# An attention and MLP block on one core: four pieces of work in other slots, and another order of V, launches and split tasks within a slot

## The diff under test

In slot 10 MEAN2_0 goes ahead of VAR1_0. W2_2 goes from slot 30 to slot 29. The second launch of slot 24 goes to slot 25. The upper part of QK5 (`k_hi`) is made by VectorE and not by ScalarE. In every slot TensorE does V ahead of the first launch, and in a slot with a second launch at its end the whole split task is done ahead of that launch.

```diff
--- before.py
+++ after.py
@@ -40,18 +40,18 @@
 
 SCHEDULE = {
     0: ["V0"], 1: ["SUM3"], 2: ["V1"], 3: ["MEAN1_0", "MEAN1_1"], 4: ["O0"], 5: ["O1"], 6: ["O2"], 7: ["V2"],
-    8: ["O3"], 9: ["SUM0"], 10: ["VAR1_0", "MEAN2_0"], 11: ["MEAN2_1", "VAR1_1"], 12: ["V3"], 13: ["QK0", "NM1"], 14: ["QK1"],
+    8: ["O3"], 9: ["SUM0"], 10: ["MEAN2_0", "VAR1_0"], 11: ["MEAN2_1", "VAR1_1"], 12: ["V3"], 13: ["QK0", "NM1"], 14: ["QK1"],
     15: ["QK2"], 16: ["VAR2_0"], 17: ["SUM1"], 18: ["VAR2_1"], 19: ["W1_0"], 20: ["W1_1"], 21: ["W1_2"],
     22: ["W1_3"], 23: ["QK3", "QK4"], 24: ["QK5", "QK6"], 25: ["SUM2"], 26: ["W2_0"], 27: ["QK7"], 28: ["W2_1"],
-    30: ["W2_2", "NM0"], 31: ["W2_3"],
+    29: ["W2_2"], 30: ["NM0"], 31: ["W2_3"],
 }
 
-TWO_LAUNCHES = (0, 2, 5, 7, 8, 13, 18, 21, 24, 27, 29)
-FIRST_TWO_LAUNCHES = (0, 2, 4, 5, 7, 8, 9, 10, 13, 18, 21, 24, 27, 29)
+TWO_LAUNCHES = (0, 2, 5, 7, 8, 13, 18, 21, 25, 27, 29)
+FIRST_TWO_LAUNCHES = (0, 2, 4, 5, 7, 8, 9, 10, 13, 18, 21, 25, 27, 29)
 SECOND_AT_END = set(TWO_LAUNCHES)
 
 AFTER_EXP = {11: ["z_hi0"], 13: ["z_hi1"], 5: ["square1_0"], 6: ["square1_1"], 12: ["square2_0"], 14: ["square2_1"]}
-READ_AFTER = {"QK5": 2, "QK6": 3}
+READ_AFTER = {"QK6": 3}
 PAIR_SUMS = {0: [("mean", 1, 0), ("mean", 1, 1)],
              8: [("square", 1, 0), ("square", 1, 1), ("mean", 2, 0), ("mean", 2, 1)],
              12: [("square", 2, 0)], 16: [("square", 2, 1)]}
@@ -59,7 +59,7 @@
 NORMALISE_FIRST = {11}
 Z_LO = {11: 0, 12: 1}
 GELU = {23}
-DVE_HI = {3, 4}
+DVE_HI = {3, 4, 5}
 JOINS = {13: 1, 30: 0}
 
 TAIL = ["SUM3", "O0", "O1", "O2", "MEAN2_0", "O3", "MEAN2_1", "VAR2_0", "VAR2_1"] + [
@@ -1016,17 +1016,13 @@
                     launches = slot_launches(b, s)
                     split = (aux_parts(task, b, image_of(task, b)) for task in names[:1 - sums])
                     split = next(split, iter(()))
-                    after_two = (s - 1) % SLOTS in (FIRST_TWO_LAUNCHES if is_first(b) else TWO_LAUNCHES)
                     after_gelu = s - 1 in GELU
                     for j in (0, 1):
                         if has(b, "attend"):
                             scores_for_exp(b, s, j)
-                    if after_two:
-                        late_times_v(b, par, s)
+                    late_times_v(b, par, s)
                     for n, i in launches[:1]:
                         scores_for_max(n, n % 2, i)
-                    if not after_two:
-                        late_times_v(b, par, s)
                     if after_gelu:
                         for _ in split:
                             pass
@@ -1044,6 +1040,9 @@
                     if has(b, "attend"):
                         scores_for_exp(b, s, 3)
                     if s in SECOND_AT_END:
+                        if launches[1:]:
+                            for _ in split:
+                                pass
                         for n, i in launches[1:]:
                             scores_for_max(n, n % 2, i)
                     for _ in split:
```

## What the kernel has to compute

```python
res = layernorm(x_tok, norm_w, norm_b)               # [B, T, 256]
q, k, v = (einsum('bsc,hcd->bshd', res, W) + b ...)  # 8 heads of 32
attn = softmax(einsum('bshd,bthd->bhst', q, k) / 16)
o = einsum('bshd,hdc->bsc', einsum('bhst,bthd->bshd', attn, v), O_W) + O_b + x_tok
m = layernorm(o, ln2_w, ln2_b)
out = gelu(m @ W1.T + b1) @ W2.T + b2 + o
```

## The kernel as it stood

| | |
|---|---|
| median of three runs | 2295.06 us (2293.22 to 2295.22) |
| profiled execution | 2289.65 us, span 2287.6 us |
| mean granted TensorE clock | 0.986 |
| TensorE (PE) busy | 2166.3 us, 95% |
| VectorE (DVE) busy | 1715.4 us, 75% |
| ScalarE (ACT) busy | 1533.9 us, 67% |
| GpSimd (POOL) busy | 1843.4 us, 81% |
| chain that ended last | PE 75%, ACT 10%, DVE 10%, issue 4% |
| TensorE waiting for DVE maxima before a launch | 40.7 us in 73 waits |
| TensorE waiting for exponentials | 33.0 us in 68 waits |

### Profiler output for the unedited kernel

One profiled execution on the slowest core, in us unless ns is written; L12 is line 12 of the kernel. 1 busy time (PEld: TensorE's weight loads), 2 busy tenths in 40 slices (PEclk: granted clock), 3 DMA queues, 4 the chain that ended last, 5 costly groups with the idle time before them and its releaser, 6 DMA issues.

```text
span 2287.6 us, 32502 instructions
## 1 busy us (share of the span) xinstructions
PE 2166.3 (95%) x12240; PEld 732.6 (32%) x12240; DVE 1715.4 (75%) x1516; ACT 1533.9 (67%) x2619; POOL 1843.4 (81%) x552
## 2 busy tenths in 40 slices
PE   6788999999999999999999999999999999998988
PEld 3322333333333333323333333333333333332222
DVE  6777777777777777777777777777777777776745
ACT  3466776767677676766767677676766767666663
POOL 3578979989897998979889897998989799787820
PEclk8799999999999999999999999999999999999999
DMA  4101112111111211111121111211111120111100
GB/s 107 32 22 45 38 38 65 47 55 30 38 56 47 65 42 45 44 38 56 47 64 30 43 42 47 65 47 51 34 38 56 47 65 20 46 47 37 56 1 37
DMA packets 66009, 104.64 MB, mean 46 GB/s; under 512 B 23872, under 2 KB 24640, under 8 KB 65856
## 3 DMA queue, kind: packets, MB, share of 16 engines
q1 hardware_dynamic: 65856, 102.57, 15.9%
HBM read 35.14 MB, written 16.78 MB: 23 GB/s over the span
## 4 chain that ended last, share of the span: by engine, by line
PE 75%; ACT 10%; DVE 10%; issue 4%; POOL 1%; SPq 0%; DMA 0%; ACTq 0%; DVEq 0%; POOLq 0%
PE scores_pv L842 34%; PE aux_ps L842 32%; PE scores_q L842 9%; DVE maxima L689 6%; ACT expo L594 4%; ACT pair_sum L513 1%; ACT hidden L599 1%; DVE x L670 1%; ACT L639 1%; ACT L599 1%; DVE z L661 1%; POOL exp_sum L379 1%; ACT hidden L506 1%; DVE y L718 1%; DVE attended L713 0%
## 5 line engine op out<-in xcount | busy, mean ns | idle before, releaser
L594 ACT ACTIVATE expo<-scores_pv 128x512 f32<-128x512 f32 x2048 | 1150.3, 597 | 510.9 <-PE scores_pv L842 498.3
L689 DVE TENSOR_REDUCE maxima<-scores_q 128x3 f32<-128x1536 f32 (+1 forms) x677 | 1180.4, 1744 | 335.7 <-PE scores_q L842 332.8
L379 POOL TENSOR_TENSOR exp_sum<-exp_sum,expo 128x2048 f32<-128x2048 f32 x294 | 1332.5, 4532 | 39.1 <-ACT expo L594 1.7
L842 PE MATMUL scores_pv<-q_stack,k_stack 97*128 97x512 f16 x2048 | 701.4, 385 | 41.0 <-ACT expo L594 33.0
L842 PE MATMUL scores_pv<-expo,v_tok 128*32 128x512 f32 x4096 | 547.0, 606 | 0.0
L379 POOL TENSOR_TENSOR exp_sum<-expo 128x2048 f32<-128x2048 f32 x62 | 281.2, 4536 | 250.8 <-PE aux_ps L842 238.1
L842 PEld LDWEIGHTS scores_pv<-q_stack,k_stack 97*128 97x128 f16 x2048 | 186.3, 97 | 662.2 <-ACT expo L594 491.6
L842 PE MATMUL scores_q<-k_hi,q_hi 32*128 32x512 f16 x2015 | 266.6, 386 | 42.4 <-DVE maxima L689 40.7
L842 PEld LDWEIGHTS scores_q<-k_hi,q_hi 32*128 32x128 f16 x2015 | 68.6, 91 | 392.1 <-issue 351.5
L842 PE MATMUL aux_ps<-pair_sum,mean_ones 128*128 128x256 f32 x496 | 144.2, 398 | 16.7 <-DVE x L670 7.1
L842 PE MATMUL aux_ps<-attended,wo 128*128 128x512 f32 x256 | 133.2, 605 | 2.2 <-DVE attended L713 2.2
(11 more groups left out here) (105 smaller groups left out, 1869.0 us busy)
## 6 DMA issues: line engine op xcount, KB each, us to landing
x<-in_x_dram SPq DMA_DIRECT2D x16, 1024.0 KB, 5.0
q_stack<-q_hi SPq DMA_DIRECT2D x256, 64.0 KB, 2.0
k_stack<-k_hi SPq DMA_DIRECT2D x256, 64.0 KB, 2.0
y<-in_x_dram SPq DMA_DIRECT2D x15, 1024.0 KB, 5.0
out_dram<-y SPq DMA_DIRECT2D x30, 512.0 KB, 2.8
k_stack<-k_lo SPq DMA_DIRECT2D x128, 64.0 KB, 2.0
q_stack<-q_lo SPq DMA_DIRECT2D x128, 64.0 KB, 2.0
x<-in_x_dram SPq DMA_DIRECT2D x2, 512.0 KB, 4.2
```

Of the source, the lines that this page charges most:

```text
L379: add(exp_sum[:], first, expo[:, t % RING], ALU.add).then_inc(tiles_added, 1)
L594: nc.scalar.activation(expo[:, s % RING, j, :], scores_t[:, (COL_TILES * s + j) % BANKS_T, :], ACT.Exp, scale=SCALE).then_inc(exp_ready, 1)
L689: nc.vector.tensor_reduce(maxima[:, of[0]:of[-1] + 1], banks[:, 0:len(of), :], AX.X, ALU.max).then_inc(max_ready, 1)
L842: return nc.tensor.matmul(dst, lhs, rhs, start=start, stop=stop, skip_group_check=True)
```

## Measured

The edit cost 4.8% of the run time.

| | before | changed |
|---|---|---|
| median | 2294.89 us | 2403.28 us (2399.85 to 2408.32) |
| ratio, 95% interval | | 1.0478 (1.0465 to 1.0490) |
| profiled span | 2287.6 us | 2401.2 us |
| TensorE busy | 2166.3 us, 95% | 2191.7 us, 91% |
| VectorE maxima in the chain that ended last | 6% | 14% |

What follows compares the result with a forecast made beforehand. TensorE, 95% busy with an in-order queue, was taken to bound the kernel. Terms of 4.5 + 1.2 - 2.4 = 3.3 us per image, over 15 images with launches about 50 us, gave 2344 us, range 2306 to 2376.

Steps and rivals of the forecast that it cites:

- Each second launch that loses the half task behind it: In ten of eleven slots with two launches, the next first launch waits for the reduction: 0.45 us each, 4.5 us per image.
- V, the product with the values, ahead of the launch in ordinary slots: In the ordinary slots, V ahead of the launch only reorders filled time; no cost was put in the sum.
- TensorE's wait for the normalised x at slot 11: At slot 11 this wait, 7.1 us over 14 images, is removed: 0.5 us less per image.
- The second launch of slot 25: In slot 25 it follows the first after two score matmuls without V: an estimated 1.2 us of new wait.
- Two waits of 0.42 us around slots 29 and 30: Waits around slots 29 and 30 are removed, 2 x 0.42 us per image.
- The k_hi taken from ScalarE: One k_hi of 0.68 us leaves ScalarE just after the gelu, where TensorE waits for exponentials: about 0.6 us gained.
- strongest case for a faster kernel: New waits fall into TensorE slack hidden by modelled ends; only removals count: 36 us less, about 2260 us; faster 0.10.

## Review

### Why the prediction was right in direction and wrong in size

The main cause of the 108 us is the turn of VectorE's reduction. A launch is three matmuls of TensorE into three banks, and VectorE's reduction must have read these before the next launch. In images 2 to 13 no launch starts less than 2.34 us after the one before: 1.76 us of reduction and about 0.58 us around it. The change takes away work that lay between launches, and TensorE waits out the turn: 200 waits of 114.9 us in all instead of 73 of 40.7 us. This is shown by shortening the reduction to 0.96 us in both kernels: the changed one then took 2257.9 us and the kernel before 2251.0 us, and 108 us of difference became 7.

Step by step, per image:

- *Each second launch that loses the half task behind it makes the next slot's first launch wait 0.45 us; ten slots, 4.5 us.* The mechanism and the count were right: in ten slots the first launch now starts at the shortest distance. Six of them grew by 0.49 to 0.50 us and two by 0.40 and 0.25 us, 3.6 us together. In slot 8 the new wait replaced one of 0.55 us (the slot shrank by 0.23 us), and slot 30 had had its wait before. With this part alone the kernel took 2335 us, 40 more, some 3 us per image, since slots 5, 8, 18 and 21 gain 0.1 to 0.2 us each.
- *V, the product with the values, ahead of the launch in ordinary slots only reorders filled time.* This is the step that failed: a term put at nothing that measured 2.8 us per image. V's 1 us used to lie between the two launches of a slot and kept them apart. With V ahead of both, and nothing else changed, the kernel took 2426 us, 131 more. The whole task ahead of the second launch gives most of that distance back, so that within the change V first is worth some 47 us: with V's old place put back the changed kernel took 2355.7 us (6.96 us per image over the kernel before became 4.15). What V first still costs is 0.16 to 0.18 us in each of slots 0, 2, 7, 13 and 27, where the task between the launches is short of the turn, 0.55 us more in slot 25, 0.6 us in slot 18 and 1.0 us in slot 10.
- *TensorE's wait for the normalised x at slot 11 goes: 0.5 us less.* It went, and slot 11 got 0.32 us shorter. But V ahead of slot 10's launch delays its reduction, the softmax division stands behind that reduction on VectorE, and TensorE waits 1.05 us for the auxiliary bank that the division frees. Slots 10 to 12 grew by 0.80 us together; 1.00 us of slot 10 came with V first alone as well.
- *The second launch of slot 25 costs 1.2 us.* TensorE waits 1.41 us there, so the size was nearly right. With V behind the first launch, the four moved pieces alone made that slot 0.74 us longer.
- *Two waits of 0.42 us around slots 29 and 30 go.* One went. The other stayed, before slot 30's first launch: with the whole of W2_2 ahead of slot 29's second launch no half task lies behind it. Behind slot 30, now without W2_2, TensorE waits 0.21 us for ScalarE's exponentials. Slots 29 to 31 grew by 0.44 us, where the terms came to some 0.4 us less (two waits of 0.42 us off, one of the ten new ones on).
- *The k_hi taken from ScalarE gives 0.6 us back.* In slot 25 the time from the first score matmul to V fell from 1.33 us (1008.08 to 1009.41) to 0.81 us (1199.79 to 1200.60). That 0.5 us came (no run parts it from the launch that left slot 24), and the launch and its wait in the same slot took more.

So the forecast of slower stood, on one true cause. The sum of 3.3 us per image was less than half of 7.0, mainly since V first, set to nothing, was worth 2.8 us. With V's old place put back the change cost 4.15 us per image; what is left over 3.3 is about the miss in slots 29 to 31 (0.61 us longer there, not 0.4 us shorter), and the smaller misses nearly cancel.

The prediction's strongest case for a faster kernel, new waits that fall into hidden slack of TensorE, didn't occur: slots 1, 3 and 6 grew by the whole 0.5 us where the trace shows 0.41 or 0.42 us of idle.

### What to carry to other kernels

Where one buffer goes back and forth between two engines, measure its turn (here 2.34 us from launch to launch) and lay the other work of the engine that waits so that every two launches are at least that far apart; a block of work that looks like filler may be what keeps them apart. When a change moves such a block, check the distance on both of its sides and in every slot: a distance gained behind one launch is lost ahead of another. A piece taken out of a short slot also has to be checked against the next limit, here ScalarE's exponentials.

### What the runs showed of the hardware

In these runs the turn is a floor: over images 2 to 13 the shortest distance between launches is 2.34 us in the kernel before, in the changed one and in all runs with the full reduction. 48 of 516 distances lie at it (under 2.36 us) before and 204 after, 4 and 17 per image. Ten of the 17 are first launches behind a second one (the term that the prediction had), seven are second launches (slots 0, 2, 7, 13, 18, 25 and 27).

The reduction takes 1758 ns for 1536 columns and 958 ns for 768, so 768 columns cost 800 ns (0.96 columns per ns) and about 158 ns don't depend on the size. The Trainium skill's page "VectorE: DVE Perf Modes" says in its section "The perf-mode tier table" that a reduction only runs at the basic rate, and in "The TRN2 errata" it gives 0.96 GHz and a measured fixed term of about 150 cycles, there for a copy. An estimate from that page, (1536 + 150) / 0.96 = 1756 ns and (768 + 150) / 0.96 = 956 ns, agrees with the 1758 and 958 ns of the trace.

A fall of the clock can come on top of a wait. With V ahead of every first launch and nothing else changed, TensorE's granted clock fell to half for 3.4 us in six of twelve images, each time 0.4 to 1.1 us after the wait of 1.41 us in slot 29, and these images took 145.5 to 145.6 us instead of 144.5. In the others the same wait was followed by no fall, so what sets it off stays open.

The idle time that a view shows before a matmul is less than what the slot loses. In an image at full clock (image 3) the changed kernel took 6.96 us longer, and TensorE's busy time rose from 132.77 to 134.03 us with the same 763 matmuls. So part of the lost time shows as busy, probably since the modelled end of the matmul ahead covers the start of a wait. (Over the whole span busy time rose by 25.4 us, but there the mean granted clock fell too, from 0.986 to 0.983.) The distance from start to start is the safer measure.
